# Where the first rows and maximum pieces of a chunk stand in the order of two attention prologues

**Profile.** One profiled execution on the slowest core, in us unless ns is written; L12 is line 12 of the kernel. 1 busy time (PEld: TensorE's weight loads), 2 busy tenths in 40 slices (PEclk: granted clock), 3 DMA queues, 4 the chain that ended last, 5 costly groups with the idle time before them and its releaser, 6 DMA issues.

```text
span 1760.8 us, 29143 instructions
## 1 busy us (share of the span) xinstructions
PE 1485.6 (84%) x8458; PEld 688.8 (39%) x8458; DVE 1251.1 (71%) x2830; ACT 940.1 (53%) x1851; POOL 437.7 (25%) x299
## 2 busy tenths in 40 slices
PE   6757575779999999999605847999999999889998
PEld 2222222433344434333405722334333344266665
DVE  8699999558888888883431156888888888144444
ACT  4743333144777777778402332677777777642121
POOL 6489899111101001101043070001100011100000
PEclk9888799976999999999657955899999999979999
DMA  2112223022211211210341242211211111000001
GB/s 78 39 60 74 81 68 114 24 77 51 56 43 41 54 41 41 55 28 15 101 146 57 59 90 78 56 43 42 55 41 41 51 37 36 1 19 18 18 18 33
DMA packets 67252, 91.56 MB, mean 52 GB/s; under 512 B 13912, under 2 KB 49952, under 8 KB 67040
## 3 DMA queue, kind: packets, MB, share of 16 engines
q1 hardware_dynamic: 65136, 86.52, 17.3%
q0 software_dynamic: 2048, 4.20, 1.2%
HBM read 74.36 MB, written 16.32 MB: 52 GB/s over the span
## 4 chain that ended last, share of the span: by engine, by line
PE 69%; DVE 18%; ACT 6%; POOL 4%; issue 2%; DMA 1%; DVEq 0%; SPq 0%; POOLq 0%; ACTq 0%
PE psum_a L1148 16%; PE psum_a L1129 15%; PE psum_b L1117 13%; DVE arena L589 6%; DVE arena L556 4%; PE psum_a L1874 4%; PE psum_b L1874 4%; PE psum_a L309 2%; PE psum_b L1883 2%; ACT psum_a L480 2%; PE psum_a L1883 2%; POOL expert_inputs L1633 2%; PE psum_a L1132 2%; DVE extra L1392 1%; ACT arena L1301 1%
## 5 line engine op out<-in xcount | busy, mean ns | idle before, releaser
L1301 ACT ACTIVATE arena<-psum_a 128x512 f32<-128x512 f32 (+3 forms) x1280 | 594.0, 538 | 136.5 <-PE psum_a L1129 72.0
L1392 DVE TENSOR_REDUCE extra<-psum_b 128x1 f32<-128x512 f32 x768 | 488.0, 684 | 59.4 <-PE psum_b L1117 51.0
L1129 PE MATMUL psum_a<-arena 75*128 75x512 bf16 (+3 forms) x1280 | 417.0, 353 | 3.2 <-ACT arena L1301 1.8
L1117 PE MATMUL psum_b<-arena 72*128 72x512 bf16 (+2 forms) x1234 | 399.9, 362 | 3.3 <-DVE extra L1392 2.3
L1148 PE MATMUL psum_a<-arena,extra 128*32 128x512 f32 (+5 forms) x2944 | 312.5, 508 | 1.8 <-ACT arena L1301 1.4
L1389 DVE CUSTOM_DVE_ANT_0 extra<-psum_b,mask_q 128x128 bf16<-128x128 f32 (+3 forms) x512 | 224.9, 487 | 41.7 <-PE psum_b L1117 28.1
L1129 PEld LDWEIGHTS psum_a<-arena 75*128 75x128 bf16 x1280 | 119.1, 98 | 280.5 <-ACT arena L1301 206.7
L294 POOL TENSOR_TENSOR arena<-arena,extra 128x1024 f32<-128x1024 f32 x48 | 170.8, 3573 | 40.9 <-DVE arena L589 28.8
L1000 POOL TENSOR_TENSOR arena<-arena 128x512 f32<-128x512 f32 x64 | 81.5, 1273 | 399.0 <-ACT arena L1292 268.1
L1117 PEld LDWEIGHTS psum_b<-arena 72*128 72x128 bf16 x1234 | 114.3, 99 | 104.8 <-DVE extra L1392 13.6
L1148 PEld LDWEIGHTS psum_a<-arena,extra 128*32 128x32 f32 x2944 | 82.2, 108 | 119.6 <-ACT arena L1301 51.2
(11 more groups left out here) (309 smaller groups left out, 1717.6 us busy)
## 6 DMA issues: line engine op xcount, KB each, us to landing
arena<-q_parts SPq DMA_DIRECT2D x186, 96.0 KB
arena<-k_parts SPq DMA_DIRECT2D x186, 96.0 KB
extra<-c_rows SPq DMA_DIRECT2D x32, 512.0 KB, 3.6
arena<-in_L_ffn_fc_w_dram SPq DMA_DIRECT2D x32, 256.0 KB, 6.2
k_parts<-arena SPq DMA_DIRECT2D x40, 128.0 KB, 2.4
q_parts<-arena SPq DMA_DIRECT2D x24, 128.0 KB, 2.4
arena<-in_L_ffn_w_dram SPq DMA_DIRECT2D x24, 128.0 KB, 2.1
expert_inputs<-zeros SPq DMA_DIRECT2D x4, 512.0 KB, 6.1
```

The source lines that it names most:

```text
L1117: m = e.matmul(ps[:, at:at + width], s.mq[0:ROWS, b, i * P:(i + 1) * P], s.mk[0:ROWS, b, c * CW:c * CW + width], start=True, stop=True)
L1129: m = e.matmul(score_bank(p)[:, at:at + width], s.ek[0:ROWS + 3, b, j * P:(j + 1) * P], s.eq[0:ROWS + 3, b, (c + 1) * CW - width:(c + 1) * ...
L1301: m = e.activation(probabilities(s, b, kind, quad, k, width), score_bank(p)[:, at:at + width], ACT.Exp)
L1392: m = e.tensor_reduce(s.mpart[:, i, c:c + 1], ps[:, at:at + length], AX.X, ALU.max)
```

**Starting point.**

| | before |
|---|---|
| time, median of 3 | 1761.51 us (1761.41 to 1762.88) |
| profiled execution: time, span | 1762.54 us, 1760.8 us |
| TensorE matmul busy | 1485.6 us (84%) |
| VectorE busy | 1251.1 us (71%) |
| ScalarE busy | 940.1 us (53%) |
| mean granted TensorE clock | 0.903 |
| chain that ended last | PE 69%, DVE 18%, ACT 6%, POOL 4%, issue 2% |
| row products L1042 (both attentions) | 48, 374 ns at the median |
| row copies L1253 | 16, 593 ns at the median |

**Task.**

```python
x = x + _L0_attn_ref(_layernorm(x), ...)      # selective scan
x = x + _L0_ffn_ref(_layernorm(x), ...)       # attention, then experts
x = x + _L1_attn_ref(_layernorm(x), ...)      # attention
x = x + _L1_ffn_ref(_layernorm(x), ...)       # experts
# each attention, for every head:
scores = jnp.where(causal, q @ k.T * HEAD ** -0.5, -inf)
out = softmax(scores) @ v
```

**Patch.** In the first attention, rows and pieces of chunk r-1 are now put into round r, right behind the split of that chunk, instead of chunk r-2. In both attentions the last rows no longer stand behind the fourth piece of chunk 2, but behind all ten, as a part of their own.

```diff
         def early_work(c):
             rows_of = [[("rows", w, r) for w in range(2)] for r in range(NC)]
             pieces = [("max", n, c) for n in BY_CHUNK[c]]
-            return rows_of[c] + (pieces if c < NC - 2 else pieces[:4] + rows_of[NC - 1] + pieces[4:])
-        EARLY_PARTS = [early_work(c) for c in range(NC - 1)]
+            return rows_of[c] + (pieces if c < NC - 1 else [])
+        EARLY_PARTS = [early_work(c) for c in range(NC)]
...
-                if L == 0 and r >= 2:
-                    order.append(("early", r - 2))
+                if L == 0 and r >= 1:
+                    order.append(("early", r - 1))
...
+            if L == 1:
+                order.append(("early", NC - 1))
             return order
...
                     if r < NC:
                         turned(r)
-                    if r >= 2:
-                        first_rows(r - 2)
-                first_rows(NC - 1)
+                    if r >= 1:
+                        first_rows(r - 1)
...
                     if r > 0:
                         split(r - 1)
                         values(r - 1)
-                    if r >= 2:
-                        early(r - 2)
+                    if r >= 1:
+                        early(r - 1)
```

**Outcome.** Run time stayed within half a per cent, up by 0.44%.

| | before | changed |
|---|---|---|
| time, median (13 runs each on one chip) | 1762.88 us (1761.41 to 1769.38) | 1770.21 us (1768.75 to 1777.11) |
| ratio, 95% interval | | 1.0044 (1.0033 to 1.0055), about +7.8 us (the medians differ by 7.3) |
| profiled execution: time, span | 1762.54 us, 1760.8 us | 1770.21 us, 1768.5 us |
| TensorE matmul busy | 1485.6 us | 1488.8 us |
| VectorE busy | 1251.1 us | 1250.8 us |

The same 29143 instructions take the same busy time within 4 us; the rest of the difference is waiting. The next fence is VectorE's timeline in the first prologue of the changed kernel: the line where each stage begins and, in brackets, how long the engine had been idle and for whom. L1390 and L1393 are the maximum reads, L1338 adds the `ot` product (first step of the statistics), L1374 begins a split.

A forecast was written before the change was run, and what follows sets the result against it. The prediction took a chain through VectorE, TensorE and ScalarE in each attention's prologue as the bound. It summed 1761.5 + 5.1 (order) + 1.2 (clock) - 0.3 (second attention) = 1767.5 us, 8 in 10 between 1763 and 1772.

The forecast's parts named there:

- What bounds the stretch: Prologue of each attention: a chain over VectorE, TensorE and ScalarE, no engine full; its gain or loss reaches the end whole.
- First round, `ot` of chunk 2 later by 2.2 us: First attention: TensorE waits for the split just finished, so `ot` 2 starts about 2.2 us later, 0.6 hidden behind `values`.
- Second round, +6.2: First attention: `ot` 3 waits for rows (2.25 us), then seven pieces read in 5.1, less what overlaps: +6.2 us.
- third round, +4.0: First attention: rows add a bubble of 2.1 us and ten pieces of chunk 2 replace seven: +4.0 us.
- Behind the last split, -7.3: First attention: only its rows remain there, so the ring starts about 7.4 us after that split begins, not 14.7: -7.3.
- I add 1.2: First attention: more TensorE waiting may bring its lower clock forward from the third chunk, rows 2.77 instead of 1.48: +1.2 us.
- The order's 5.1: First attention: sum of the three rounds' delays and the gain behind the last split, before the clock term: +5.1 us.
- Second attention, -0.3 from two idle times merged into a shorter one: Second attention: chunk 3's rows behind all ten pieces merge idle times of 2.79 and 1.18 us into about 3.7: -0.3.
- The way to no loss: First attention: `ot` 2 and 3 have slack, early reads fill VectorE's idle time: about 1759 us; within 0.2% given 0.22.

**Why the prediction was right in its cause and short in one term.**

The forecast was +6.0 us, 1767.5; measured were 1770.21 and a ratio of 1.0044 (1.0033 to 1.0055), about +7.8 us, within its range of 1763 to 1772.

**Main cause, stated outright.** In the first attention's prologue TensorE works its list in order. It now waits until VectorE has split a chunk's q and k, runs that chunk's row products, waits for ScalarE's copy of them and runs all of the chunk's maximum pieces, before it may start the next chunk's `ot` (the product that closes the scan block for that chunk) or projections, on which VectorE's next stage hangs. What ran beside other work, one chunk late, became serial. In the profiled executions the first scores of the attention loop come 86.44 us behind the first split instead of 77.26: +9.2 us.

Four kernels bear on it. With only the first attention changed, the kernel took 1.0059 (1.0046 to 1.0072) of the time before, so the loss lies there. With only chunk 0's rows and pieces moved up one round, it took 1.0038 (1.0026 to 1.0050), and in its trace statistics, last split and first scores all came 3.5 us late. With the rows freed from the wait for their own split and nothing else moved, the ring (the pieces of the last chunk) started 10.1 us earlier than in the changed kernel and the first scores 8.1 earlier. With products added that keep TensorE busy in the waits, the first scores came 5.9 us earlier. The last two are readings of one trace each: the times of these kernels, 1.0033 (1.0017 to 1.0049) and 1.0036 (1.0025 to 1.0047), don't show the saving.

**What bounds the stretch** (a chain through three engines in a prologue, behind which the attention loop only shifts): right. From the last maximum of the first head on, the loops took 445.8 to 445.9 us in both kernels.

**First round, `ot` of chunk 2 later by 2.2 us**: +3.5. The 1.3 us that are missing are the row products. The forecast took them at 1.48 us; they took 2.77, because TensorE had stood idle for 3.87 us ahead of them and ran at the lower clock. Where the added products filled that wait they took 1.48.

**Second round, +6.2**: +7.0; **third round, +4.0**: +5.5. The steps are the ones named (rows, then seven and ten pieces in front of the next stage), again with rows at 1.91 and 2.74 us. With the rows' wait gone 3.7 and 1.7 us of the two stayed, so both parts, the wait and the pieces in front, are real.

**Behind the last split, -7.3**: -6.9 (7.81 us from that split to the ring, 7.4 forecast). This is the one part in which the change does what its order suggests: the ten pieces of chunk 2 no longer stand behind the last split. It gives back less than half of the 16.1 us by which that split is late.

**The step that failed in size: "I add 1.2" for the lower clock, "from the third chunk".** The first prologue lost 9.2 us where 5.1 + 1.2 = 6.3 were forecast. The lower clock came with the first chunk already, and the row products of that one round used up the 1.2. The forecast took the full clock for the first two rounds because the rows of before had it; but before, these products stood right behind others, and the waits that the change puts in front of them were left out of that reading. With the waits filled, all four sets of rows took 1.48 us and the first scores came 5.9 us earlier than in the changed kernel and 3.3 later than before. That isn't quite like for like, since the last rows of before were slow themselves (2.77 us): with them counted, the two shares of the 9.2 us are an estimate of 4.6 each (3.3 + 1.29 for the order, 5.9 - 1.29 for the clock). The order's 5.1 was then near, and the clock's 1.2 was too small by about 3.4 us. This split of the loss rests on traces. A page of the Trainium skill, "TensorE: Matmul & The Clock Gate", section "Back-to-back issue gap", gives an isolated spacing of N/1.2 ns at the lower and N/2.4 + 2.5 at the full clock. By that rule six products of 512 columns differ by about 1.3 us between the two levels (an estimate, 6 x 0.211); the traces agree, 2.77 against 1.48.

**Second attention, -0.3 from two idle times merged into a shorter one**: the sign and size of the trace (-0.4) are luck. The merged wait of VectorE is 3.98 us and the two were 2.79 and 1.18, the same sum, where 3.7 was forecast. The 0.4 us by which split to ring is shorter (14.08 against 14.47) appear with the old order too: 14.11 in one kernel whose second attention is as before, 14.52 in another. With this part alone the kernel took 1.0014 (1.0004 to 1.0025) of the time before, which no wait in its trace explains. Part by part the ratios add up to 1.0073, above the 1.0044 of both together, so at the level of 2 to 3 us the times of these kernels don't add, and what this small part costs stays open.

**How near the total came** is partly luck as well. In the profiled executions 9.2 us are lost in the first prologue and 1.9 come back in the second, where the forecast had 0.3; two kernels with the old second attention gained 0.7 and 1.5 over the same stretch, so that isn't the change.

**The way to no loss** (slack on `ot` of chunks 2 and 3): there was none. `ot` of chunk 3 started at 371.80 instead of 360.74, and the last split came 16.1 us later.

**What to carry to other kernels.**

When an engine works a list in order, an item that depends on the newest result holds everything behind it. Here such items ran beside other work as long as they were kept one chunk late, and having them "at once" cost 9.2 us. A wait put in front of TensorE was paid for twice, once as a wait (3.87 us in the first round) and once in what ran behind it at the lower clock (2.77 instead of 1.48 us); so read the duration of a product from a row that also stood behind a wait. When one wait is taken away, look for what comes next: with the rows freed, the loads behind the late last split took 2 of the 10 us gained. And before a small gain is put down to a change, look for it in kernels that don't have the change.

**What the runs showed of the hardware.**

The times of one kernel lie in groups about 4 us apart (before, 13 runs: eight at 1761.4 to 1763.0, four at 1766.4 to 1766.7, one at 1769.4), and two profiled executions show a step of that size at the start of an attention loop, in how long TensorE stays at the lower clock although it is busy. That this step is what parts the groups is likely but wasn't shown, since one execution of each kernel was profiled. The fences give busy time and granted clock (third number from the end) in stretches of the second attention, first of the kernel before, then of the one with chunk 0 alone at once.

```profile
1105.00:1110.00 5.00, 4.92 (x16) 1.89 (x16) 4.50 (x12) 1.65 (x5) 0.00 (x0) 0.50 0.64 146
1110.00:1115.00 5.00, 5.00 (x21) 1.67 (x20) 2.75 (x7) 2.08 (x6) 0.00 (x0) 0.50 0.00 0
1115.00:1120.00 5.00, 5.00 (x39) 2.14 (x38) 4.03 (x8) 3.67 (x9) 0.00 (x0) 0.97 0.00 0
```

```profile
1110.00:1115.00 5.00, 5.00 (x28) 2.37 (x25) 3.82 (x9) 3.13 (x8) 0.00 (x0) 0.50 0.16 34
1115.00:1120.00 5.00, 5.00 (x27) 1.59 (x20) 1.54 (x5) 2.19 (x4) 0.00 (x0) 0.50 0.00 0
1120.00:1125.00 5.00, 5.00 (x22) 1.70 (x20) 3.36 (x5) 2.24 (x5) 0.00 (x0) 0.50 0.00 0
1125.00:1130.00 5.00, 5.00 (x37) 1.76 (x33) 3.66 (x6) 4.05 (x8) 0.00 (x0) 0.95 0.02 3
```

The first scores stood at 1107.57 and 1109.29; full clock (2.4 GHz) came near 1115 in one and near 1125 in the other, with TensorE busy for 4.9 to 5.0 of every 5 us at the lower level (1.2 GHz) from the first scores until then. From the first scores to the first sum of a pair of heads this made 63.92 and 67.87 us, 4.0 apart, and the next five pairs took 53.5 each in both. The first attention of the kernel whose rows don't wait took 67.88 us as well. A change that is worth a few us in this kernel is therefore read from the trace, relative to a point ahead of it, and only then from the median.
